# Values' bias added at the split of the outputs, weight halves shared by two engines, FFN loads in six pieces

**Trace summary.** The page is one execution under the profiler, slowest core; times in us unless marked ns, Lnnn a source line. Parts: engine busy times, 40 slices in busy tenths (PEclk is TensorE's granted clock), DMA queues, the critical chain, the costliest instruction groups (busy, mean ns, idle before and its releaser), DMA issues.

```text
span 313.7 us, 7989 instructions
## 1 busy us (share of the span) xinstructions
PE 267.0 (85%) x3010; PEld 193.6 (62%) x3014; DVE 238.9 (76%) x477; ACT 198.3 (63%) x539; POOL 214.1 (68%) x267
## 2 busy tenths in 40 slices
PE   5888987389679999889999999999999589896642
PEld 4656655358548878668788778887786243343431
DVE  3768779537937788498788799788858638996996
ACT  3578888427526777286786667788722359985900
POOL 3569999938938996677779788986762416560352
PEclk9999999959959999999999999999999769999998
DMA  7936946956913599337568747458780000000123
GB/s 244 359 112 135 153 101 143 218 109 144 208 33 69 70 137 169 69 74 100 101 99 115 151 80 97 69 88 123 115 170 0 0 0 3 0 0 1 42 94 134
DMA packets 93236, 32.38 MB, mean 103 GB/s; under 512 B 82357, under 2 KB 92942, under 8 KB 93198
## 3 DMA queue, kind: packets, MB, share of 16 engines
q1 hardware_dynamic: 93084, 31.86, 52.3%
q10 hardware_dynamic: 50, 0.01, 0.0%
q0 software_dynamic: 64, 0.00, 0.0%
HBM read 9.45 MB, written 2.10 MB: 37 GB/s over the span
## 4 chain that ended last, share of the span: by engine, by line
PE 43%; POOL 21%; DVE 17%; DMA 6%; issue 5%; ACT 5%; SPq 1%; POOLq 0%; DVEq 0%; ACTq 0%
PE bank L1104 24%; POOL prob L522 8%; POOL prob L519 5%; PE bank L1160 4%; PE pv L1104 4%; DVE hq L1042 4%; DMA xT<-x 3%; PE bank L1337 3%; PE bank L1209 3%; DVE y L1084 2%; DVE peaks L1061 2%; ACT prob L654 2%; DMA probT<-prob 1%; PE bank L1151 1%; PE pv L1127 1%
## 5 line engine op out<-in xcount | busy, mean ns | idle before, releaser
L522 POOL TENSOR_TENSOR prob<-prob 128x480 f16<-128x480 f32 x64 | 70.6, 1104 | 5.3
L654 ACT ACTIVATE prob<-bank,exp_bias 128x120 f32<-128x120 f32 x256 | 71.5, 362 | 2.1
L519 POOL TENSOR_SCALAR prob<-prob 128x480 f16<-128x480 f32 x64 | 39.3, 614 | 32.8 <-ACT prob L654 32.3
L851 DVE TENSOR_REDUCE bank<-bank 128x4 f32<-128x480 f32 x64 | 39.2, 658 | 20.9 <-PE bank L1160 20.7
L1104 PE MATMUL bank<-xT,Wq_hi 128*128 128x512 f16 x128 | 40.1, 397 | 7.5 <-DMA xT<-x 6.6
L1104 PE MATMUL bank<-Wo_hi,oT_hi 128*128 128x256 f16 x128 | 35.4, 276 | 1.0 <-DVE x_sb L894 0.9
L1104 PE MATMUL bank<-Wo_lo,oT_hi 128*128 128x256 f16 x128 | 35.3, 276 | 0.0
L1104 PE MATMUL bank<-Wo_hi,oT_lo 128*128 128x256 f16 x128 | 35.2, 275 | 0.0
L1104 PEld LDWEIGHTS pv<-v_hi,probT 120*128 120x128 f16 x512 | 27.4, 99 | 4.5 <-DMA probT<-prob 0.7
L669 ACT ACTIVATE k_hi<-bank,bk_sb 128x240 f16<-128x240 f32 x32 | 14.9, 465 | 24.2 <-PE bank L1104 24.2
L1104 PE MATMUL pv<-v_hi,probT 120*128 120x65 f16 x512 | 29.7, 195 | 0.5 <-DMA probT<-prob 0.3
(11 more groups left out here) (173 smaller groups left out, 742.8 us busy)
## 6 DMA issues: line engine op xcount, KB each, us to landing
x_sb<-in_x SPq DMA_DIRECT2D x4, 512.0 KB, 3.7
out<-y SPq DMA_DIRECT2D x8, 256.0 KB, 2.1
Wk_stage<-in_L_xattn_Wk SPq DMA_DIRECT2D x4, 256.0 KB, 5.9
Wv_stage<-in_L_xattn_Wv SPq DMA_DIRECT2D x4, 256.0 KB, 6.0
Wq_stage<-in_L_xattn_Wq SPq DMA_DIRECT2D x4, 256.0 KB, 6.2
Wo_f<-in_L_xattn_Wo SPq DMA_DIRECT2D x1, 1024.0 KB, 8.8
probT<-prob SPq DMA_TRANSPOSE x64, 3.2
ctx_sb<-in_ctx SPq DMA_DIRECT2D x4, 240.0 KB, 3.7
```

The costliest lines, as they stand in the source:

```text
L519: nc.gpsimd.tensor_scalar(prob16[:, ring, hd, 0, :, 0:SK], prob[:, ring, hd], 1.0, 0.0, ALU.mult, ALU.add).then_inc(split_hi[hd], 1)
L522: nc.gpsimd.tensor_tensor(prob16[:, ring, hd, 1, :, 0:SK], prob[:, ring, hd], prob16[:, ring, hd, 0, :, 0:SK], ALU.subtract).then_inc(spli ...
L654: last = nc.scalar.activation(prob[:, ring, hd, u], S_bank[hd][:, u * SK:(u + 1) * SK], ACT.Exp, bias=exp_bias[:, ring, hd, u:u + 1], scal ...
L851: nc.vector.tensor_reduce(S_bank[hd][:, 4 * SK:4 * SK + 4], S_bank[hd][:, 0:4 * SK].rearrange("p (u k) -> p u k", u=4), X, ALU.max).then_i ...
```

**Timings so far.**

| what | value |
|---|---|
| time, median of 3 runs | 313.65 us (311.76 to 316.69) |
| profiled execution: its time / its span | 315.54 us / 313.7 us |
| TensorE (PE) busy | 267.0 us, 85% |
| VectorE (DVE) busy | 238.9 us, 76% |
| ScalarE (ACT) busy | 198.3 us, 63% |
| GpSimd (POOL) busy | 214.1 us, 68% |
| chain that ended last, by engine | PE 43%, POOL 21%, DVE 17%, DMA 6%, issue 5%, ACT 5% |
| 30 to 45 us: busy of PE / POOL / DVE | 13.17 / 14.28 / 11.16 us of 15 |
| 60 to 75 us: busy of PE / POOL / DVE; granted clock | 11.25 / 9.08 / 4.60 us of 15; 0.77 |
| 105 to 130 us: busy of PE / POOL / DVE; granted clock | 25.00 / 21.82 / 19.05 us of 25; 1.00 |

**Task.**

```python
qh = (q @ Wq + bq).reshape(b, n_q, H, D)      # q: layer norm of x, (8, 256, 256)
kh = (k @ Wk + bk).reshape(b, n_k, H, D)      # k = v: the context, (8, 120, 256)
vh = (v @ Wv + bv).reshape(b, n_k, H, D)
scores = jnp.einsum('bnhd,bmhd->bhnm', qh, kh)
causal = jnp.triu(jnp.ones((n_q, n_k), dtype=bool), k=1)
scores = jnp.where(causal, -jnp.inf, scores)
att = jax.nn.softmax(scores / np.sqrt(D), axis=-1)
att_out = jnp.einsum('bhnm,bmhd->bnhd', att, vh).reshape(b, n_q, H * D)
x = x + att_out @ Wo + bo
...
xq = _act_fake_quant(_layernorm(x), clip_x[0])    # I = 704
gate = jnp.einsum('bsh,ih->bsi', xq, _weight_fake_quant(w_gate))
up = jnp.einsum('bsh,ih->bsi', xq, _weight_fake_quant(w_up))
h = _act_fake_quant(jax.nn.silu(gate) * up, clip_down[0])
x = x + jnp.einsum('bsi,hi->bsh', h, _weight_fake_quant(w_down))
```

**Modification.** The values' bias is no longer folded into a constant row of the output by way of Wo: ScalarE and VectorE add it where they split the turned outputs (each row of probabilities sums to one, so adding it behind the weighted mean is the same sum). The output bias is loaded by a DMA that repeats it in all partitions. The low parts of Wv's chunks 1 to 3 are made by VectorE, those of Wk's by GpSimd, which scales the chunk first; ScalarE scales in its own call. The FFN weights come in six pieces in steps 5, 6, 7, 9, 10 and 13, and some steps of the weight work and of the bias additions are moved. The core of the diff:

```diff
-        WT_STEPS = {27: (0,), 29: (1,), 31: (2, 3)}
+        WT_STEPS = {26: (0,), 28: (1,), 30: (2,), 31: (3,)}
-        WS_STEPS = {-2: 2, 0: 3}
-        BO_STEP, CLIP_STEP = 8, 8
+        CLIP_STEP = 8
-        XB_STEPS = {9: (0, 0), 10: (0, 1), 13: (1, 0), 14: (1, 1), 20: (2, 0), 21: (2, 1), 22: (3, 0), 25: (3, 1)}
-        PAD_STEP, WSCALE_STEP = 12, 23
-        WMAX_STEPS = {14: (0, 0, 3), 15: (0, 3, 6), 16: (1, 0, 3), 17: (1, 3, 6), 22: (2, 0, 2)}
-        ROUND_STEPS = {24: (0, 0, 3), 25: (0, 3, 6), 26: (1, 0, 3), 27: (1, 3, 6), 28: (2, 0, 1), 29: (2, 1, 2)}
+        XB_STEPS = {5: (0, 0), 7: (0, 1), 8: (1, 0), 13: (1, 1), 18: (2, 0), 20: (2, 1), 21: (3, 0), 25: (3, 1)}
+        PAD_STEP, WSCALE_STEP = 12, 22
+        WMAX_STEPS = {14: (0, 0, 3), 15: (0, 3, 6), 16: (1, 0, 3), 17: (1, 3, 6), 19: (2, 0, 2)}
+        ROUND_STEPS = {23: (0, 0, 3), 24: (0, 3, 6), 25: (1, 0, 3), 26: (1, 3, 6), 27: (2, 0, 1), 28: (2, 1, 2)}
+        LOAD_STEPS = {5: (0, 0), 6: (0, 1), 7: (1, 0), 9: (1, 1), 10: (2, 0), 13: (2, 1)}
...
-                if g in (4, 6):
-                    dst, w = ((wg_f, w_gate), (wu_f, w_up))[g // 2 - 2]
-                    full = (IT - 1) * P
-                    sp.dma_start(dst[:, 0:IT - 1, :], w[0:full, :].rearrange("(t p) n -> p t n", p=P)).then_inc(ffn_w_in, 16)
-                    sp.dma_start(dst[0:ILAST, IT - 1, :], w[full:I, :]).then_inc(ffn_w_in, 16)
-                if g == 7:
-                    sp.dma_start(wd_f[:, :, 0:I], w_down.rearrange("(t p) n -> p t n", p=P)).then_inc(ffn_w_in, 16)
+                if g in LOAD_STEPS:
+                    which, half = LOAD_STEPS[g]
+                    if which == 2:
+                        sp.dma_start(wd_f[:, half, 0:I], w_down[half * P:(half + 1) * P, :]).then_inc(wd_in, 16)
+                    else:
+                        dst, w = ((wg_f, w_gate), (wu_f, w_up))[which]
+                        t0, t1 = ((0, 3), (3, IT - 1))[half]
+                        sp.dma_start(dst[:, t0:t1, :], w[t0 * P:t1 * P, :].rearrange("(t p) n -> p t n", p=P)).then_inc(ffn_w_in, 16)
+                        if half:
+                            sp.dma_start(dst[0:ILAST, IT - 1, :], w[(IT - 1) * P:I, :]).then_inc(ffn_w_in, 16)
...
             def add_bias(pair, i):
                 if pair == 0:
-                    pool.wait_ge(bo_done, 1)
-                    pool.wait_ge(out_added, 2 * i + 2)
-                elif i == 0:
+                    pool.wait_ge(bo_in, 16)
+                    pool.wait_ge(ln_done, 1)
+                else:
                     pool.wait_ge(ln_pool, 2 * pair)
                 xs = x_sb[:, pair * TP + 2 * i:pair * TP + 2 * i + 2, :]
                 nc.gpsimd.tensor_tensor(xs, xs, bo_all[:, :].unsqueeze(1).broadcast_to((P, 2, DM)),
                                         ALU.add).then_inc(xb_done, 1)
-            def weights_scaled(c):
+            def wk_low(c):
+
                 cols = slice(c * WC, (c + 1) * WC)
-                pool.wait_ge(w_in[c], 48)
-                for n in ("Wk", "Wv"):
-                    nc.gpsimd.tensor_scalar(Wstage[n][:, :, cols], Wstage[n][:, :, cols], WSCALE, 0.0,
-                                            ALU.mult, ALU.add).then_inc(w_scaled, 1)
-
-            def value_bias(quarter):
-
-                for i in range(2):
-                    slot = 2 * quarter + i
-                    last = nc.gpsimd.tensor_scalar(bv_wo[:, min(quarter, 1), i, :], Wo_f[:, slot, :], bv_sb[:, slot:slot + 1], 0.0,
-                                                   ALU.mult, ALU.add)
-                last.then_inc(bv_times, 1)
-
-            def value_bias_sum(quarter):
-
-                pool.wait_ge(bv_times, quarter + 1)
-                if quarter > 1:
-                    pool.wait_ge(bo_chain, quarter - 1)
-                nc.gpsimd.tensor_tensor(bv_wo[:, 0], bv_wo[:, 0], bv_wo[:, 1], ALU.add).then_inc(bo_chain, 1)
-
-            def weights_low(c):
-                cols = slice(c * WC, (c + 1) * WC)
-                for i, n in enumerate(("Wk", "Wv")):
-                    pool.wait_ge(w_hi, 3 * c + i + 1)
-                    nc.gpsimd.tensor_tensor(W16[n][1][:, :, cols], Wstage[n][:, :, cols], W16[n][0][:, :, cols],
-                                            ALU.subtract).then_inc(wkv_lo, 1)
+                pool.wait_ge(w_hi, 3 * c + 1)
+                pool.wait_ge(wk_lo, c)
+                nc.gpsimd.tensor_scalar(Wstage["Wk"][:, :, cols], Wstage["Wk"][:, :, cols], WSCALE, 0.0,
+                                        ALU.mult, ALU.add).then_inc(wk_scaled, 1)
+                pool.wait_ge(wk_scaled, c)
+                nc.gpsimd.tensor_tensor(W16["Wk"][1][:, :, cols], Wstage["Wk"][:, :, cols], W16["Wk"][0][:, :, cols],
+                                        ALU.subtract).then_inc(wk_lo, 1)
             first_rstd(0)
             pool.dma_start(clips[:, 0:1], clip_x.rearrange("(a n) -> a n", a=1)).then_inc(clip_in, 16)
             pool.dma_start(clips[:, 1:2], clip_down.rearrange("(a n) -> a n", a=1)).then_inc(clip_in, 16)
-            weights_scaled(1)
-
             def split(n, hd):
                 ring = n % 2
...
-                    weights_low(W_STEPS[g])
-                if g in WS_STEPS:
-                    weights_scaled(WS_STEPS[g])
-                if g == 5:
-                    pool.wait_ge(bias_scaled, 1)
-                    pool.wait_ge(wo_in, 16)
-                    value_bias(0)
-                    value_bias(1)
-                if g in (6, 7):
-                    value_bias_sum(g - 5)
-                    pool.wait_ge(bo_chain, g - 5)
-                    value_bias(g - 4)
-                if g == BO_STEP:
-                    value_bias_sum(3)
-                    pool.wait_ge(bo_chain, 3)
-                    nc.gpsimd.tensor_tensor(bv_wo[:, 0, 0, :], bv_wo[:, 0, 0, :], bv_wo[:, 0, 1, :], ALU.add).then_inc(bo_chain, 1)
-                    pool.wait_ge(bo_chain, 4)
-                    pool.wait_ge(bo_in, 16)
-                    nc.gpsimd.tensor_tensor(bv_wo[0:1, 0, 0, :], bv_wo[0:1, 0, 0, :], bo_row[:, :], ALU.add).then_inc(bo_summed, 1)
+                    wk_low(W_STEPS[g])
...
-            act.dma_start(bo_row[:, :], bo.rearrange("(a n) -> a n", a=1)).then_inc(bo_in, 16)
+            act.dma_start(bo_all[:, :], bo.rearrange("(a n) -> a n", a=1).broadcast_to((P, DM))).then_inc(bo_in, 16)
...
-                        act.wait_ge(w_scaled, 2 * c + i - 1)
+                        act.wait_ge(w_in[c], 48)
-                                         scale=1.0 if c else WSCALE).then_inc(w_hi, 1)
+                                         scale=WSCALE).then_inc(w_hi, 1)
...
-                nc.scalar.activation(oT[0][:, n % SLOTS, :], turned_view(n)[:, :], ACT.Copy).then_inc(ot_hi, 1)
+                nc.scalar.activation(oT[0][:, n % SLOTS, :], turned_view(n)[:, :], ACT.Identity,
+                                     bias=bv_sb[:, n % SLOTS:n % SLOTS + 1]).then_inc(ot_hi, 1)
...
-                if g == BO_STEP:
-                    act.wait_ge(bo_psum, 1)
-                    nc.scalar.activation(bo_all[:, :], O_bank[:, 0:DM], ACT.Copy).then_inc(bo_done, 1)
...
-                nc.vector.tensor_tensor(oT[1][:, n % SLOTS, :], turned_view(n)[:, :], oT[0][:, n % SLOTS, :],
-                                        ALU.subtract).then_inc(ot_lo, 1)
+                nc.vector.scalar_tensor_tensor(out=oT[1][:, n % SLOTS, :], in0=turned_view(n)[:, :],
+                                               scalar=bv_sb[:, n % SLOTS:n % SLOTS + 1], in1=oT[0][:, n % SLOTS, :],
+                                               op0=ALU.add, op1=ALU.subtract).then_inc(ot_lo, 1)
-                    if m < SLOTS:
-                        dve.wait_ge(xb_done, m % TP // 2 + 1)
-                elif m >= SLOTS:
-                    dve.wait_ge(xb_done, 2 * (m // SLOTS) + 2)
+                else:
+                    dve.wait_ge(xb_done, 2 * (m // SLOTS) + m % TP // 2 + 1)
...
-                    dve.wait_ge(ffn_w_in, 16 * 5)
+                    dve.wait_ge(ffn_w_in, 16 * 6)
+                    if which == 2:
+                        dve.wait_ge(wd_in, 16 * 2)
...
                     transposed_outputs(g - 1)
                 for m in finished(g):
                     second_stats(m)
+                if (g - 1) in W_STEPS:
+                    weight_low(W_STEPS[g - 1], "Wv", 2, wv_lo)
                 if (g - 1) in WQ_STEPS:
                     wq_low(WQ_STEPS[g - 1])
                 if (g - 1) in WO_STEPS:
...
-                    pe.wait_ge(wkv_lo, 2 * (slot // 2) + 2)
+                    pe.wait_ge(wk_lo, slot // 2 + 1)
+                    pe.wait_ge(wv_lo, slot // 2 + 1)
...
-                if m == BO_STEP - OUT_LAG + 1:
-                    pe.wait_ge(bo_done, 1)
...
-                if g == BO_STEP:
-                    pe.wait_ge(bo_summed, 1)
-                    pe.wait_ge(out_added, outs_until(g))
```

(21 more changed lines are left out.)

**Effect.** Run time went down by 4.0%.

| | before | after |
|---|---|---|
| time, median of 4 runs | 314.46 us (311.76 to 316.69) | 300.98 us (300.2 to 302.05) |
| profiled execution: span | 313.7 us | 300.3 us |
| PE / DVE / ACT / POOL busy, us | 267.0 / 238.9 / 198.3 / 214.1 | 261.4 / 242.2 / 200.5 / 199.8 |

The ratio of the times is 0.960, with a 95% interval of 0.952 to 0.968: faster by 4%. Ratios here leave out executions more than 1.5% above the fastest of their kernel, so a ratio need not be the quotient of the medians beside it.

A forecast was written before the change was run, and what follows sets the result against it. In the first eleven slots it took GpSimd's chain (20 to 57 us), then TensorE's waits, as the limit; from 90 us TensorE bounds most steps. Terms totalled about 12 us: 313.65 - 12 = 302 us, 294.5 to 308.5 us 8 times in 10.

The forecast's parts named there:

- The bias sum: Second pair, TensorE: 4.1 us of wait and a 1.22 us matmul go, 5.3 us; GpSimd's freed time brings perhaps 1 us more.
- Values' low parts moved from GpSimd to VectorE: Chain from 20 to 57 us: two low halves of 1.15 us each and one scaling leave GpSimd, about 3 us.
- The loads behind the turn of x: Second pair's turn: two issues of 0.57 us and an unshared 5.70 us transfer save about 1.8 of 6.0 us wait.
- One addition off the chain near 130 us: One addition of the output bias to x leaves a chain piece near 130 us: 1 us gained.
- The feed-forward block: The FFN stage after the head slots: not touched by the change, no gain or loss forecast.
- The strongest way to a slower kernel: Six loads, to step 13, each delay turning probabilities some 3 us: 18 us against 12 gained, 320 us; slower 0.03.

**Why the prediction was right, and where its steps were off.**

The forecast was 302 us; the kernel takes 300.98 us, and the largest term is the one forecast. The main cause of the outcome is the removal of the sum of bv times Wo: put alone into the kernel before it brought 7.0 us between the queries of slots 10 and 12 (18.9 to 11.9 us), and 308.05 us against 312.51 for the whole kernel, a ratio of 0.980 (0.971 to 0.989). "The queries of slot n" is the start of the ScalarE call that rounds them, once in each of the 32 slots. Step by step:

- **The bias sum, forecast at 5.3 us and 1 us more for GpSimd's freed time.** 6.3 us in the changed kernel. The wait of 4.1 us and the matmul of 1.22 us were read rightly; the reason given for the last 1 us was not, and that the term came out at 6.3 us is luck in that part. The rest is TensorE's clock. Having stood from 83.8 to 87.9 us, TensorE was granted 0.50, the lower of its two levels (1.2 of 2.4 GHz), for 6.8 us from 86.4 us on. With 18 matmuls put into that wait, and the wait kept, the granted clock stayed at 1.00, the bias matmul took 0.70 us, and the way from the end of the sum to the queries of slot 12 fell from 12.2 to 9.7 us. The Trainium skill's page "TensorE: Matmul & The Clock Gate", section "What's actually happening", says that how busy the engine has been sets its clock, and that idle means half rate; by that rule, this trace agrees: the level fell in the idle time and did not in the filled one. So the wait had to be priced with 2.5 us of slow work behind it: 4.1 us, 0.70 us for the matmul at the full clock and 2.5 us make 7.3, and with the sum removed alone 7.0 us were measured. These leave nothing for the freed GpSimd time; the addition moved into step 8 even took 0.7 us back (11.9 us from slot 10 to 12 without it, 12.6 with it).
- **Values' low parts moved from GpSimd to VectorE, forecast at 3 us.** This step missed. The slots up to 7 gained 0.3 us, and the move alone gave 311.30 us against 312.51, a ratio of 0.998 (0.994 to 1.002). The sum counted what leaves GpSimd on the chain, and took VectorE to have room because it was less filled than GpSimd in the mean (11.16 of 15 us from 30 to 45 us). But the call lands directly ahead of 1.4 us of statistics, 0.4 us of aggregates and the row maxima of the next slot, which VectorE runs without a pause: with the move alone slot 3 came 0.8 us later, counted from slot 0. When GpSimd had less to do it waited for the exponentials, 14.5 us in the changed kernel from 15 to 92 us, against 7.6 us before. There is a smaller price as well, in the changed kernel: a call of this kind takes 0.69 us with GpSimd idle (at 10.68 us), the one at 26.19 us takes 0.87 us while GpSimd splits, and that split takes 1.41 us where its like take 1.10. The Trainium skill's page "GPSIMD Engine Reference", section "Specifications", has the two engines share their SBUF interfaces, with contention where a VectorE instruction has two SBUF inputs; this call has two, and the trace agrees. That this contention is the cause was not tried.
- **The loads behind the turn of x, forecast at 1.8 us.** 2.5 us in the changed kernel, from slot 7 to 8, and 3.6 us as the only edit. The turn starts 1.5 us earlier (56.41 against 57.91 us) and takes 1.2 us less (4.48 against 5.70), where the forecast allowed 1.2 and about 0.6. The 1.1 us between 2.5 and 3.6 us are the clock again: six matmuls behind the wait took 2.72 us at the low clock in one and 1.63 us, mostly ahead of its fall, in the other. Whether the later loads or their smaller pieces did it was not tried apart.
- **One addition off the chain near 130 us, forecast at 1 us.** 2.6 us. The addition itself takes 1.26 us on the chain, near the price put on it; but VectorE's output tile waited 4.2 us, from the end of its queries' call to 131.2 us, for the splits, the variance and the addition that GpSimd had in front. With both additions of that pair put back into steps 13 and 14, and VectorE waiting for both, the stretch from slot 16 to 18 went from 12.5 to 15.1 us, and the kernel to 304.04 us. Less the 0.7 us of step 8, moving them is worth some 1.9 us, an estimate from the stretches.
- **The feed-forward block, forecast as unchanged.** Its work is unchanged, and still 2.2 us of the two traces' difference lie there (93.8 and 91.6 us from slot 31 to the end). It goes with low-clock stretches there, 10.2 us in one piece before, and two of 3.4 us after. In the five other traces, of kernels with the same work in this block, it took 90.7 to 94.1 us: 90.7 and 91.1 us with 3.4 us in the first low stretch, 92.4 with 6.8, 94.0 and 94.1 with 10.2. So these 2.2 us are not credited to the change.
- **The strongest way to a slower kernel, loads in six pieces that hold up the turning of probabilities.** It did not come: with the pieces alone, the way from slot 8 to 31 took 153.3 us, and 153.4 in the kernel before.

The forecast total of 12 us was near in part by luck: a term 2.7 us too large (the low parts) stood against terms too small by 0.7 us (the turn) and 1.6 us (the addition), and against the 2.2 us in the feed-forward block that no term had.

**What to carry to other kernels.**

Price a wait of TensorE as the wait plus the slower work behind it, and look at the granted clock just behind the gap: here a wait of 4.1 us cost 7.0 us with its matmul. The slower work counts where TensorE is the limit behind the gap, as it was here. Before moving a call to an engine with more idle time, look at what stands directly behind the new place in that engine's order; a call ahead of the reduction that the next step waits for can cost its full length, here 0.8 us. A wait on a slow engine holds what is queued behind it as well: here the row maxima stood behind an output tile that waited 4.2 us. Having it name only the half it needs looks right, but was tried here only together with moving the call.

**What the runs showed of the hardware.**

Keeping TensorE busy through one wait did not end its low stretches in the steps behind it. In the run with 18 added matmuls the granted clock held 1.00 from 67 us to 121.8 us, then was 0.50 for 3.4 us, behind a pause of 2.0 us in one piece:

```profile
118.00:120.00 2.00, 0.94 (x26) 1.00 1.56 116
120.00:122.00 2.00, 1.06 (x5) 0.94 0.88 195
122.00:124.00 2.00, 2.00 (x28) 0.50 0.02 3
```

These are the stretch, its length, busy us of PE, granted clock, DMA share and GB/s. The pause is a wait for the turn of x for the third pair (start us, us, what; then us in total, times, longest us):

```profile
114.64 6.16 DMA xT<-x
```

```profile
PE bank L1104 <- DMA xT<-x: 2.0, 1, 2.0
```

In the six other traces the same turn took 4.4 to 4.7 us. TensorE did not wait for it in the kernel before, and waited 1.1 us in the run without the bias sum. Why it took 6.16 us in this execution stays open.

The kernel before has two pauses near 130 us, for the additions to x, and its clock stayed at 1.00 there:

```profile
PE bank L1104 <- DVE v_lo L871: 1.2, 1, 1.2
PE bank L1104 <- DVE x_sb L894: 0.9, 1, 0.9
```

Together they are as long as the 2.0 us above, but with work between them. A low clock also did not always cost time: of the 3.4 us some 2.3 lie behind the queries of slot 16, and from slot 16 to 18 that run took 15.0 us, as the kernel before did at the full clock. There TensorE was not the limit.
